# Key copies moved from VectorE to ScalarE, behind ScalarE's evacuation of the keys

## The chip, the cores and the metric

One Trainium2 chip, all eight of its NeuronCores in use. Each core works on 4 of the 32 batches and nothing passes between cores. The metric is the device time of one execution, in microseconds, of the slowest core.

## What is computed

Two layers. Each is a cross attention of 100 queries (width 128, 16 heads of 8) to 1444 context rows (width 96), added to `x` through a tanh gate, and then an expert layer, added through another gate.

```python
x = x + tanh(g_xattn[0]) * xattn(layernorm(x), ctx, Wq, bq, Wk, bk, Wv, bv, Wo, bo)   # keys: ctx @ Wk + bk
x = x + tanh(g_ffn[0])   * experts16(layernorm(x))        # attention inside, 16 experts
x = x + tanh(g_xattn[1]) * xattn(layernorm(x), ctx, ...)
x = x + tanh(g_ffn[1])   * top2_of_8_experts(x)
```

## The kernel before

Batches and layers make 8 passes on each core (j = 0 to 7: layer j // 4, batch j % 4). The main block is a software pipeline over steps -2 to 8 (`STEPS`), each cut into 48 slots of time (`UNITS`: 12 tiles of keys by 4 groups of heads). In step n, PE, ACT and DVE do the scores, the exponentials and the weighing of the values of pass n, once in each slot; beside that the same step does the later parts of the preparation of pass n + 1 (the values "V", the rest of the products "M", the row maxima "T") and the earlier ones of pass n + 2 (the keys "K", the queries "X" and "Q", the first products "N"), and finishes pass n - 1 ("O", "A", "W") and the expert layer of earlier batches ("FX" to "FO", "RX", "RL"). Steps -2 and -1 have no scores; the keys are made in steps -2 to 5.

Everything that is not a score goes through four PSUM buffers, `slot0` to `slot3`, in one fixed order for all engines (`OTHERS`, `TURN`): PE's n-th filling of a slot waits until the filling four places before it was read (`slot_read`). Each engine has its instructions in order of the 48 slots, so one that waits holds all behind it on its engine. ACT does in each slot first the exponential of the scores (L637; PE may be three ahead of it, `NE`), then what the table puts there.

The keys of a pass are made in three thirds (`CUT`: 484, 480 and 480 columns), "K" 0, 1 and 2, in slots 5, 6 and 10 (16 later in step -1). PE multiplies (L952), and ACT evacuates with the bias into `k32`, 128 partitions by 1444 columns of f32 (L572, `evacuate`). DVE's `high_keys` (L700 to L711, in slots 6, 9 and 12) then makes of each third

- `k_r`, which PE multiplies with the spread queries `Qm` to find each row's maximum (L963): a rounded copy of thirds 0 and 1 (L710), and for the last third the difference of thirds 2 and 1 (L707), so that one product gives the maximum of two thirds: ACT evacuates its positive part (L617, `over`), and DVE adds it to the product of third 1 while it takes the maximum (L727). DVE takes the maximum of third 0 by itself (L723);
- `ks[:, 0]`, the bf16 copy (L711, `k_hi`), from which POOL makes the other two bf16 parts by three subtractions for each third (L512, L514, L517, `split_keys`). SP writes all three to a scratch tensor in HBM (`kscr`, L463, `k_out`), and reads them back into `Kp` (L457) for the scores.

The first write of a pass to `ks[:, 0]` waits for `k_out` of the pass before (L704), as the buffer is single. `k_r` has two buffers. SP issues in order: pass n's pack, the shift rows (`mscr`), the queries, and then the write of the keys; POOL spreads the queries (L525) before it splits the keys in passes 0 and 1, and behind it in later ones.

Of the kernel before, what the change touches and what calls it, by code (L numbers as in the profile page):

```python
# [18 lines left out]
ALU, ACT, AX = mybir.AluOpType, mybir.ActivationFunctionType, mybir.AxisListType  # L19
# [27 lines left out]
CUT = [0, 484, 964, NK]  # L47
NTH = len(CUT) - 1
NPAIR = CUT[3] - CUT[2]
assert CUT[2] - CUT[1] == NPAIR  # L50
DIFF, PLAIN, BASE = range(NTH)
THIRD_OF = {DIFF: 2, PLAIN: 0, BASE: 1}
# [81 lines left out]
def prep(step):  # L134

    return step + 2 if 0 <= step + 2 < PASSES else None
# [6 lines left out]
def main(step):  # L143
    return step if 0 <= step < PASSES else None
# [6 lines left out]
def gated_batch(step):  # L151

    return step - 1 if 0 <= step - 1 < B else None
# [6 lines left out]
def routed_batch(step):  # L160
    return step - 1 - B if 0 <= step - 1 - B < B else None
# [33 lines left out]
def key_split_at(step, i):  # L195
    return K_SPLIT_AT[i] + (SECOND_LATER if step == STEPS[1] else 0)
# [7 lines left out]
def slot_number(step, kind, i):  # L204
    return TURN[step, kind, i] % NSLOT


def slot_count(step, kind, i):

    return TURN[step, kind, i] // NSLOT + 1  # L210


def rounded(ap):
    return ap.bitcast(F32R)
# [90 lines left out]
def pipeline(nc, env, ap, moe_w):  # L305
# [9 lines left out]
    k32, kr, ks = env["k32"], env["kr"], env["ks"]  # L315
# [3 lines left out]
    with st:  # L319
# [7 lines left out]
        k_r, Qm = env["k_r"], env["Qm"]  # L327
# [36 lines left out]
        k_hi, k_round, k_res, k_split, k_out = (sem(n) for n in ("k_hi", "k_round", "k_res", "k_split", "k_out"))  # L364
        qx_ok, q_split, q_out, qm_ok = (sem(n) for n in ("qx_ok", "q_split", "q_out", "qm_ok"))
        m_ready, m_split, m_out = (sem(n) for n in ("m_ready", "m_split", "m_out"))
# [16 lines left out]
        def wait_read(eng, step, kind, i=0):  # L383
            eng.wait_ge(slot_read[slot_number(step, kind, i)], slot_count(step, kind, i))

        def now_read(ins, step, kind, i=0):
            ins.then_inc(slot_read[slot_number(step, kind, i)], 1)
# [53 lines left out]
        with nc.Block() as block:  # L441
# [121 lines left out]
            def _(act):  # L563
                def evacuate(step, kind, i):
                    src, done = slot_of(step, kind, i), None
                    j = INDEX[kind](step)
# [54 lines left out]
                                                    accum_out=rsum[:, 0:1])  # L621
                    if done is not None:
                        now_read(done, step, kind, i)

                act.wait_ge(w_in, W_LOADS)
                for step in STEPS:
# [38 lines left out]
            def _(dve):  # L665
# [20 lines left out]
                def begin(name, stage):  # L686
                    under_way.append((name, stage))
# [9 lines left out]

                NEEDED = {"X": "queries", "FX": "tokens", "RX": "tokens", "FL": "norms", "FA": "pairs"}

                def high_keys(step, i):  # L700
                    j = prep(step)
                    wait_read(dve, step, "K", i)
                    if i == 0 and j >= 1:
                        dve.wait_ge(k_out, 16 * j)  # L704
                    third = slice(CUT[i], CUT[i + 1])
                    if i == THIRD_OF[DIFF]:
                        nc.vector.tensor_tensor(rounded(k_r[:, j % 2, third]), k32[:, third], k32[:, CUT[1]:CUT[2]],  # L707
                                                ALU.subtract).then_inc(k_round, 1)
                    else:
                        nc.vector.tensor_copy(rounded(k_r[:, j % 2, third]), k32[:, third]).then_inc(k_round, 1)  # L710
                    nc.vector.tensor_copy(ks[:, 0, third], k32[:, third]).then_inc(k_hi, 1)  # L711

                def maximum(step, kind, n):
                    i, part = n // NTH, n % NTH
# [98 lines left out]
                def normalise_gated(b):  # L813

                    if b >= 1:
                        dve.wait_ge(xs_ok, XS_PARTS * b)
                    last = yield from layer_norm(nc, linked, x_sb[:, cols(b, D)], fxn[:], ln_work)
                    last.then_inc(fx_ok, 1)

                def gated_norms(b):  # L820

                    yield from linked(nc.vector.scalar_tensor_tensor(ss[:], rstd[:], rstd[:, 0:1], mv[:, 1:2], ALU.mult, ALU.mult))
                    yield from linked(nc.vector.tensor_scalar(ss[:], ss[:], ROOT_SCALE * D, ROOT_SCALE * 1e-24, ALU.mult, ALU.max))
                    yield from inverse_root(nc, linked, frs[:], ss[:], root_bits[:], root_t[:])
# [13 lines left out]
                def direction_norms():  # L838

                    dve.wait_ge(sim_sum, 1)  # L840
                    yield from linked(nc.vector.tensor_scalar(ssq[:], o_ps[:, 0:FE], 1e-24, ROOT_SCALE, ALU.max, ALU.mult))
                    nc.vector.memset(o_ps[:], 0.0).then_inc(sums_clear, 1)

                def normalise_directions():

                    yield from inverse_root(nc, linked, sim_r[:], ssq[:], sim_bits[:], sim_t[:])
                    yield from linked(nc.vector.tensor_tensor(sim_n, sim_n, sim_r[:], ALU.mult))
                    dve.wait_ge(gates_ok, 2)
                    yield from linked(nc.vector.tensor_scalar_add(gs, gs, 1.0))
                    yield from linked(nc.vector.reciprocal(gs, gs))  # L850
# [61 lines left out]
                for step in STEPS:  # L912
                    for s in range(UNITS):
                        if s == LN_AT and step == STEPS[1]:
                            begin("directions", direction_norms())
                        if s == LN_AT and main(step) == 0:
                            begin("directions", normalise_directions())
                        if s == LN_AT and gated_batch(step) is not None:
                            begin("tokens", normalise_gated(gated_batch(step)))
                            begin("norms", gated_norms(gated_batch(step)))  # L920
                        if s == LN_AT and routed_batch(step) is not None:
                            begin("tokens", normalise_routed(routed_batch(step)))
                        if s == RWD_AT and expert_batch(step) is not None:
                            begin("pairs", weigh_pairs(step))
                        if s == GATE_AT and gated_batch(step) is not None:
                            begin("weights", weigh(step))
                        if s == ROUTE_AT and routed_batch(step) is not None and step < STEPS[-1]:
                            begin("weights", route_batch(step))
                        if s == LNQ_AT and prep(step) is not None and step > STEPS[0]:
                            begin("queries", normalise_queries(step))  # L930
                        for i in range(NTH):
                            if s == key_split_at(step, i) and prep(step) is not None:
                                high_keys(step, i)
                        for kind, i in users_at(step, s):

                            if kind in NEEDED:
                                finish(NEEDED[kind])
                            use(step, kind, i)
                        advance(PACE)
# [474 lines left out]
```

## Time and profile before

| what | value |
|---|---|
| median of 3 runs | 528.18 us (526.59 to 529.08) |
| the profiled execution | 524.56 us |
| its span on the slowest core (core 0) | 522.7 us |
| spans of the eight cores | 516.6 to 522.7 us |
| busy on core 0: PE, DVE, ACT, POOL | 440.1, 348.6, 303.3, 151.5 us |
| share of the span | 84%, 67%, 58%, 29% |
| granted clock of TensorE, mean over core 0 | 0.929 |

Busy times are sums over a span of several regimes: steps -2 and -1 (to 59 us), which have no scores; steps 0 to 7 (59 to about 440 us); and the last expert layer, which makes no keys. So the shares say little on which engine ends a stretch. That is read from the waits, which name the releaser, and from the timeline at the place in question.

### The profile page before, as it was taken

How to read it: one execution, taken by the hardware profiler on the slowest of the kernel's cores; microseconds unless marked ns; L12 is line 12 of the kernel's file. 1: busy time of each engine (PE TensorE's matmuls, PEld its weight loads, DVE VectorE, ACT ScalarE, POOL GpSimd, SP SyncE). 2: the span in 40 equal slices, each digit the busy share in tenths (PEclk: the TensorE clock that was granted, in tenths of full speed). 3: DMA queues.
4: the chain of work that ended last, by engine and by line, in shares of the span. 5: the costliest groups of instructions: out<-in, count | busy, mean ns of one | idle time of the engine just before them, and what ended most of it. 6: DMA issues, size and time to landing. Idle time of an engine off the chain costs nothing. (4 is left out here: it accounts for less than half of the span.)

```text
span 522.7 us, 13785 instructions; the slowest of 8 cores (516.6 to 522.7 us)
## 1 busy us (share of the span) xinstructions
PE 440.1 (84%) x5222; PEld 326.1 (62%) x5222; DVE 348.6 (67%) x980; ACT 303.3 (58%) x692; POOL 151.5 (29%) x127
## 2 busy tenths in 40 slices
PE   1594879898799979989798979998989787699996
PEld 0262457666576757777676757676666454577774
DVE  3898586776955897388738794678755203695663
ACT  0352576775666676468546766578768486363331
POOL 1635380161502522161306150432000040144510
PEclk9997598997999998999799989999989879599999
DMA  8959674275049103930175006900771940000000
GB/s 182 235 125 159 122 129 64 71 133 87 2 115 163 13 3 102 144 46 3 64 130 96 3 3 153 135 4 3 169 120 57 320 129 1 1 1 2 0 0 18
DMA packets 19008, 43.15 MB, mean 83 GB/s; under 512 B 4823, under 2 KB 5879, under 8 KB 18815
## 3 DMA queue, kind: packets, MB, share of 16 engines
q1 hardware_dynamic: 18943, 42.27, 39.6%
q8 instruction: 43, 0.70, 0.7%
q14 instruction: 22, 0.18, 0.2%
HBM read 32.04 MB, written 10.08 MB: 81 GB/s over the span
## 5 line engine op out<-in xcount | busy, mean ns | idle before, releaser
L637 ACT ACTIVATE probs<-scores 128x400 f32<-128x400 f32 (+1 forms) x384 | 177.4, 506 | 83.0 <-PE scores L1043 81.9
L963 PE MATMUL slot<-k_r,Qm 128*128 128x480 f32 (+1 forms) x312 | 142.4, 494 | 10.5 <-DVE k_r L707 4.7
L1043 PE MATMUL scores<-Qp,Kp 99*128 99x200 bf16 (+1 forms) x768 | 125.7, 263 | 8.3 <-ACT probs L637 6.1
L723 DVE TENSOR_REDUCE mx<-slot 128x1 f32<-128x484 f32 x104 | 68.4, 658 | 65.2 <-PE slot L963 64.8
L1043 PEld LDWEIGHTS scores<-Qp,Kp 99*128 99x128 bf16 (+1 forms) x768 | 61.3, 106 | 55.4 <-issue 24.8
L1057 PE MATMUL o_ps<-probs,V 128*9 128x100 f32 (+1 forms) x3072 | 90.2, 261 | 1.1 <-issue 1.1
L1057 PEld LDWEIGHTS o_ps<-probs,V 128*9 128x9 f32 (+1 forms) x3072 | 65.2, 94 | 20.5 <-issue 9.6
L963 PEld LDWEIGHTS slot<-k_r,Qm 128*128 128x128 f32 x312 | 63.0, 209 | 22.6 <-issue 8.6
L617 ACT ACTIVATE over<-slot 128x480 f32<-128x480 f32 x104 | 59.9, 576 | 21.8 <-PE slot L963 21.6
L727 DVE CUSTOM_DVE_ANT_0 over<-slot,over 128x480 f32<-128x480 f32 x104 | 67.8, 652 | 3.3 <-PE slot L963 2.9
L512 POOL TENSOR_TENSOR key_space<-key_space 128x480 f32<-128x480 f32 (+1 forms) x24 | 27.0, 1127 | 118.4 <-DVE key_space L711 118.4
L525 POOL TENSOR_TENSOR Qm<-q,columns 128x1600 fp32r<-128x1600 f32 x8 | 23.0, 2872 | 110.5 <-DVE q L754 110.5
L952 PE MATMUL slot<-ctx,wkv 96*128 96x480 f32 (+1 forms) x48 | 25.8, 625 | 11.0 <-PEq L399 11.0
L957 PE MATMUL slot<-wkv,ctx 96*128 96x128 f32 (+1 forms) x192 | 31.3, 288 | 4.0 <-DVE mx L723 4.0
L1207 ACT ACTIVATE silu<-clip 128x400 f32<-128x400 f32 x33 | 17.7, 536 | 25.9 <-DVE clip L1254 25.8
L957 PEld LDWEIGHTS slot<-wkv,ctx 96*128 96x128 f32 (+1 forms) x192 | 28.6, 196 | 6.5 <-DVE mx L723 4.6
L579 ACT ACTIVATE V<-slot 128x256 f32<-128x256 f32 (+1 forms) x48 | 18.8, 392 | 19.7 <-PE slot L957 19.7
L517 POOL TENSOR_TENSOR key_space<-key_space 128x480 bf16<-128x480 f32 (+1 forms) x24 | 28.6, 1192 | 1.9
L514 POOL TENSOR_TENSOR key_space<-key_space 128x480 bf16<-128x480 f32 (+1 forms) x24 | 27.0, 1125 | 0.0
L1172 PE MATMUL y_ps<-hT,key_space 128*128 128x400 f32 x64 | 27.0, 508 | 0.0
L1267 DVE TENSOR_TENSOR hT<-silu,up_ps 128x400 f32<-128x400 f32 x29 | 16.5, 570 | 10.6 <-PE up_ps L1088 9.2
L572 ACT ACTIVATE key_space<-slot,columns 128x480 f32<-128x480 f32 (+1 forms) x24 | 15.8, 662 | 10.9 <-PE slot L952 10.8
(227 smaller groups left out, 616.0 us busy)
## 6 DMA issues: line engine op xcount, KB each, us to landing
kscr<-key_space SPq DMA_DIRECT2D x8, 1083.0 KB, 6.9
Kp<-kscr SPq DMA_DIRECT2D x8, 1083.0 KB
Kp<-kscr SPq DMA_DIRECT2D x8, 722.0 KB
expert_space<-in_f_wgu SPq DMA_DIRECT2D x1, 4096.0 KB, 17.8
Kp<-kscr SPq DMA_DIRECT2D x8, 361.0 KB
ctx<-in_ctxT SPq DMA_DIRECT2D x4, 541.5 KB, 18.3
expert_space<-in_f_w SPq DMA_DIRECT2D x1, 2048.0 KB, 21.7
Qp<-qscr SPq DMA_DIRECT2D x8, 150.0 KB
```

What stands on the lines that cost most here:

```text
L512: nc.gpsimd.tensor_tensor(kr[:, third], k32[:, third], ks[:, 0, third], ALU.subtract).then_inc(k_res, 1)
L514: nc.gpsimd.tensor_tensor(ks[:, 1, third], k32[:, third], ks[:, 0, third], ALU.subtract).then_inc(k_res, 1)
L517: nc.gpsimd.tensor_tensor(ks[:, 2, third], kr[:, third], ks[:, 1, third], ALU.subtract).then_inc(k_split, 1)
L617: done = nc.scalar.activation(over[:, (MT * j + tile) % 2, :], src[:, 0:NPAIR], ACT.Relu)
L637: nc.scalar.activation(probs[0:w, n % NP_], scores[0:w, n % NE, 0:QW], ACT.Exp).then_inc(exped, 1)
L723: now_read(nc.vector.tensor_reduce(mx[:, 0, i:i + 1], src[:, 0:CUT[1]], AX.X, ALU.max), step, kind, n)
L727: now_read(nc.vector.tensor_tensor_reduce(more, src[:, 0:NPAIR], more, 1.0, -3.0e38, ALU.add, ALU.max, mx[:, 1, i:i + 1]), step, kind, n)
L957: last = nc.tensor.matmul(slot[0:KW[t], c:c + D], ctx_sb[:, j % B, KS[t]:KS[t] + KW[t]], wv_sb[:, j // B, :], start=True, stop=True)
L963: last = nc.tensor.matmul(slot[:, 0:CUT[part + 1] - CUT[part]], rounded(Qm[:, j % 2, cols(i // NTH, P)]), rounded(k_r[:, j % 2, CUT[part]: ...
L1043: last = nc.tensor.matmul(scores[0:KW[n], unit % NE, cols(a, 2 * NQ)], Kp[0:ROWS + SH, nb, g, KS[n]:KS[n] + KW[n]], Qp[0:ROWS + SH, nb, co ...
L1057: last = nc.tensor.matmul(o_ps[32 * a:32 * a + HD + 1, cols(q, NQ)], V[0:KW[n], j % 2, n, 4 * q + a, :], probs[0:KW[n], unit % NP_, cols(a ...
L1172: nc.tensor.matmul(y_ps[:, 0:TOK], sdn if e == E else wdn[:, e, c, :], hT[:, k % NB, :], start=(k == 0), stop=(k == NC - 1)).then_inc(down ...
```

## The change

ACT gets `round_keys`, which it runs right behind its evacuation of each third: it waits for its own evacuation (`slot_read`), makes the bf16 copy, and for thirds 0 and 1 the rounded copy. The waits for `k_out` and, for `k_r`, for the maxima of two passes before (`m_ready`, which DVE met by its order) are now ACT's. DVE keeps only the difference, in slot 12, which waits for thirds 1 and 2 and for the two rounded copies.

```diff
                     if done is not None:
                         now_read(done, step, kind, i)
+                    if kind == "K":
+                        round_keys(step, j, i)
+
+                def round_keys(step, j, i):
+
+                    third = slice(CUT[i], CUT[i + 1])
+                    wait_read(act, step, "K", i)
+                    if i == 0 and j >= 1:
+                        act.wait_ge(k_out, 16 * j)
+                    nc.scalar.activation(ks[:, 0, third], k32[:, third], ACT.Copy).then_inc(k_hi, 1)
+                    if i != THIRD_OF[DIFF]:
+                        if i == 0 and j >= 2:
+                            act.wait_ge(m_ready, j - 1)
+                        nc.scalar.activation(rounded(k_r[:, j % 2, third]), k32[:, third], ACT.Copy).then_inc(k_round, 1)
...
-                def high_keys(step, i):
-                    j = prep(step)
-                    wait_read(dve, step, "K", i)
-                    if i == 0 and j >= 1:
-                        dve.wait_ge(k_out, 16 * j)
-                    third = slice(CUT[i], CUT[i + 1])
-                    if i == THIRD_OF[DIFF]:
-                        nc.vector.tensor_tensor(rounded(k_r[:, j % 2, third]), k32[:, third], k32[:, CUT[1]:CUT[2]],
-                                                ALU.subtract).then_inc(k_round, 1)
-                    else:
-                        nc.vector.tensor_copy(rounded(k_r[:, j % 2, third]), k32[:, third]).then_inc(k_round, 1)
-                    nc.vector.tensor_copy(ks[:, 0, third], k32[:, third]).then_inc(k_hi, 1)
+                def key_differences(step):
+                    j, third = prep(step), slice(CUT[2], CUT[3])
+                    wait_read(dve, step, "K", 1)
+                    wait_read(dve, step, "K", THIRD_OF[DIFF])
+                    dve.wait_ge(k_round, NTH * j + 2)
+                    nc.vector.tensor_tensor(rounded(k_r[:, j % 2, third]), k32[:, third], k32[:, CUT[1]:CUT[2]],
+                                            ALU.subtract).then_inc(k_round, 1)
...
-                        for i in range(NTH):
-                            if s == key_split_at(step, i) and prep(step) is not None:
-                                high_keys(step, i)
+                        if s == key_split_at(step, THIRD_OF[DIFF]) and prep(step) is not None:
+                            key_differences(step)
```

ACT's instructions at the start of step -2, before and with the change. `key_space<-slot` is the evacuation, `key_space<-key_space` the bf16 copy, `k_r<-key_space` the rounded copy, and `xqT` the normalised queries, from which PE makes the first queries.

```order
L572 ACTIVATE key_space<-slot,columns 128x484
L572 ACTIVATE key_space<-slot,columns 128x480
L585 ACTIVATE xqT<-slot 128x100
L572 ACTIVATE key_space<-slot,columns 128x480
L617 ACTIVATE over<-slot 128x480 x4
```

```order
L572 ACTIVATE key_space<-slot,columns 128x484
L633 ACTIVATE key_space<-key_space 128x484
L637 ACTIVATE k_r<-key_space 128x484
L572 ACTIVATE key_space<-slot,columns 128x480
L633 ACTIVATE key_space<-key_space 128x480
L637 ACTIVATE k_r<-key_space 128x480
L585 ACTIVATE xqT<-slot 128x100
L572 ACTIVATE key_space<-slot,columns 128x480
L633 ACTIVATE key_space<-key_space 128x480
L617 ACTIVATE over<-slot 128x480 x4
```

Four copies now stand ahead of `xqT`, and a fifth ahead of the first `over`.

ACT's instructions of slots 5 to 12 of a step with expert work (steps 2 to 5), before and with the change. `probs` are the exponentials, and `prT` is what PE waits for before its product L1013 of the expert layer.

```order
L637 ACTIVATE probs<-scores 128x400
L572 ACTIVATE key_space<-slot,columns 128x484
L637 ACTIVATE probs<-scores 128x400
L572 ACTIVATE key_space<-slot,columns 128x480
L637 ACTIVATE probs<-scores 128x400
L617 ACTIVATE over<-slot 128x480
L605 ACTIVATE prT<-slot 100x100
L637 ACTIVATE probs<-scores 128x400 x3
L572 ACTIVATE key_space<-slot,columns 128x480
```

```order
L572 ACTIVATE key_space<-slot,columns 128x484
L633 ACTIVATE key_space<-key_space 128x484
L637 ACTIVATE k_r<-key_space 128x484
L651 ACTIVATE probs<-scores 128x400
L572 ACTIVATE key_space<-slot,columns 128x480
L633 ACTIVATE key_space<-key_space 128x480
L637 ACTIVATE k_r<-key_space 128x480
L651 ACTIVATE probs<-scores 128x400
L617 ACTIVATE over<-slot 128x480
L605 ACTIVATE prT<-slot 100x100
L651 ACTIVATE probs<-scores 128x400 x3
L572 ACTIVATE key_space<-slot,columns 128x480
```

Four copies now stand between the first evacuation and `over` and `prT`, with two exponentials among them.

DVE's instructions in the same slots 9 to 12, before and with the change.

```order
L889 TENSOR_TENSOR expert_space<-slot,rwd 100x1024
L710 CAST k_r<-key_space 128x480
L711 CAST key_space<-key_space 128x480
L727 ISA over,mx<-slot,over 128x480
L727 ISA mx 128x1
L778 TENSOR_TENSOR gated<-slot,rows 100x128
L780 SCALAR_TENSOR_TENSOR x_sb<-gated,tg,x_sb 100x128
L707 TENSOR_TENSOR k_r<-key_space 128x480
L711 CAST key_space<-key_space 128x480
```

```order
L898 TENSOR_TENSOR expert_space<-slot,rwd 100x1024
L736 ISA over,mx<-slot,over 128x480
L736 ISA mx 128x1
L787 TENSOR_TENSOR gated<-slot,rows 100x128
L789 SCALAR_TENSOR_TENSOR x_sb<-gated,tg,x_sb 100x128
L719 TENSOR_TENSOR k_r<-key_space 128x480
L732 TENSOR_REDUCE mx<-slot 128x1
```

Two copies are gone ahead of the maximum L727 (now L736), and one behind the difference L707 (now L719).

## Rows read from the trace of the kernel before

**Rows 1.** Waits of PE, whole span: waited for, us in total, times, longest.
```profile
PE slot L967 <- DVE mmax L731: 20.1, 7, 5.9
PE scores L1043 <- ACT probs L637: 6.1, 11, 3.4
PE slot L963 <- DVE k_r L707: 4.7, 1, 4.7
PE slot L1018 <- DVE mx L727: 3.0, 4, 0.8
```

**Rows 2.** Groups of instructions by form, ACT: busy us, mean ns, idle before.
```profile
L572 ACT ACTIVATE key_space<-slot,columns 128x480 f32<-128x480 f32 x16 | 10.6, 661 | 8.4 <-PE slot L952 8.3
L1224 ACT ACTIVATE xc_hi<-xc 128x400 fp32r<-128x400 f32 x7 | 3.8, 539 | 8.1 <-DVE xc L1275 8.0
L658 ACT ACTIVATE k_r<-expert_space 128x256 fp32r<-128x256 f32 x1 | 0.4, 417 | 3.7 <-DMA expert_space<-in_f_wgu 3.7
```

**Rows 3.** The same view, DVE.
```profile
L711 DVE CAST key_space<-key_space 128x480 bf16<-128x480 f32 x16 | 14.6, 911 | 0.0
L710 DVE CAST k_r<-key_space 128x484 fp32r<-128x484 f32 x8 | 3.3, 407 | 3.9 <-DMA kscr<-key_space 2.4 <-ACT key_space L572 1.5
```

**Rows 4.** Timeline, start: start us, duration, operation, [idle before].
```profile
14.33 1.22 ACT L572 ACTIVATE key_space<-slot,columns 128x484 f32<-128x484 f32 x2
15.44 0.25 ACT L585 ACTIVATE xqT<-slot 128x100 f32<-128x100 f32 x1
16.53 0.32 DVE L754 TENSOR_SCALAR q<-slot,columns 128x100 f32<-128x100 f32 x1
22.84 5.25 PE L963 MATMUL slot<-k_r,Qm 128*128 128x480 f32 x12 [4.70 <-DVE k_r L707]
```

**Rows 5.** Timeline, step -1.
```profile
37.66 0.66 ACT L572 ACTIVATE key_space<-slot,columns 128x484 f32<-128x484 f32 x1 [0.91 <-PE slot L952]
38.74 1.27 SPq L457 DMA_DIRECT2D Kp<-kscr  x2
39.60 0.56 ACT L617 ACTIVATE over<-slot 128x480 f32<-128x480 f32 x1
44.42 0.32 DVE L754 TENSOR_SCALAR q<-slot,columns 128x100 f32<-128x100 f32 x1
50.90 0.37 PE L967 MATMUL slot<-ident,mmax 128*13 128x128 f32 x1 [5.86 <-DVE mmax L731]
```

**Rows 6.** Timeline, step 0 (three rows) and step 1 (the last).
```profile
64.27 0.67 ACT L572 ACTIVATE key_space<-slot,columns 128x484 f32<-128x484 f32 x1 [0.39 <-PE slot L952]
66.44 0.41 DVE L710 CAST k_r<-key_space 128x484 fp32r<-128x484 f32 x1 [2.40 <-DMA kscr<-key_space]
78.91 0.71 PE L957 MATMUL slot<-wkv,ctx 96*128 96x128 f32 x4 [2.95 <-DVE mx L723]
120.76 1.06 PE L957 MATMUL slot<-wkv,ctx 96*128 96x128 f32 x4 [1.09 <-DVE mx L723]
```

**Rows 7.** Timeline, step 4, which stands for steps 2 to 5.
```profile
274.67 0.66 ACT L572 ACTIVATE key_space<-slot,columns 128x484 f32<-128x484 f32 x1 [0.28 <-PE slot L952]
276.24 0.66 ACT L572 ACTIVATE key_space<-slot,columns 128x480 f32<-128x480 f32 x1 [0.52 <-PE slot L952]
277.21 0.31 PE L980 MATMUL slot<-ident,heads 100*128 100x100 f32 x1 [0.49 <-DVE mx L727]
277.64 0.27 ACT L605 ACTIVATE prT<-slot 100x100 f32<-100x100 f32 x1
278.85 0.31 PE L1013 MATMUL slot<-v,prT 100*100 100x64 f32 x2
279.69 1.22 DVE L889 TENSOR_TENSOR expert_space<-slot,rwd 100x1024 f32<-100x1024 f32 x1
282.18 0.56 PE L1018 MATMUL slot<-ident,expert_space 100*128 100x100 f32 x4 [0.75 <-DVE mx L727]
286.20 1.99 PE L1023 MATMUL slot<-expert_space 128*100 128x128 f32 x16 [0.77 <-DVE mx L723]
```

## Prediction

> **What bounds the kernel now.** I read the waits of each engine first, then the groups by form for prices, then the timeline where keys are made. PE is the engine to follow. Its largest wait is for the row maxima, 20.1 us in 7 times; it waited once, 4.7 us, for the difference of the first keys, and for ACT's exponentials only 6.1 us in 11 [rows 1]. So there are two regimes. In steps -2 and -1 DVE and ACT are a chain and PE idles: 4.70 us before the first product [rows 4], 5.86 us before the first transposed maxima [rows 5]. What comes later on that chain comes later at the end. From step 0 on PE sets the pace, and DVE holds it at a few places behind the keys: in each of four steps (2 to 5) by 0.49, 0.75 and 0.77 us [rows 7], in step 0 by up to 2.95 and in step 1 by 1.09 us at its largest [rows 6].
>
> **Prices.** A copy in ACT from SBUF to SBUF is not in the keys' code before, but two forms of the same kind are: 417 ns at 256 columns, 539 at 400 [rows 2]. That is 0.85 ns a column, so 607 ns at 480. By "VectorE: DVE Perf Modes", the section on the TRN2 errata, of the Trainium skill, such an instruction takes 224 cycles plus one per column at 1.2 GHz, an estimate of 587 ns; the trace is near it. Two evacuations of about 661 ns each end 1.22 us after the first began [rows 2, 4], so a start follows a start by 0.56 us, 0.1 less than the duration; copies in a row cost about 0.50 each. The first copy of a third must also see the evacuation's end, which forgoes that 0.1, and some 0.05 for the signal: 0.15. A third with two copies holds ACT 1.15 us longer, the last third 0.65: 2.95 a pass, 23.6 us over 8 passes. DVE loses 16 copies L710 of 0.41 us (6.5 us; eight of them in [rows 3], the others are alike), and 24 copies L711: 14.6 us for 16, and 8 of 0.41, 3.3 [rows 3]; in all 24.4 us. The 16 average 911 ns because many of them stand against POOL's subtractions; alone they take about what L710 takes. So the work is moved at par: what decides is where each engine was late.
>
> **The start (step -2).** Four copies stand ahead of `xqT` on ACT, which began at 15.44 [rows 4]: +2.3 us. Behind it come, with nothing between that could absorb it, PE's query product, DVE's `q` (16.53), POOL's spreading, DVE's query parts and the difference L707, which PE waits for [rows 4]. The DVE copies that are gone stood ahead of `q`, in time that DVE had to spare. **+2.3**; bounds 2.0 (copies at 0.43) and 2.6.
>
> **Step -1.** ACT's first evacuation ends at 38.33; `k_out` is there only when SP can go on to read the scratch, at 38.74 [rows 5]. So ACT waits 0.4, does two copies, and again two behind the next evacuation, before `over` (39.60 before, now near 42.0). PE's fillings stand behind ACT's unread slots, four places back, so the values and the third evacuation come over 2 us later; its copy adds 0.65 ahead of the next `over` and `xqT`. In all ACT has 0.4 + 2.95 = 3.35 us more; idle gaps of 0.4 to 0.9 us between its evacuations (0.91 before the first) [rows 5] take up some 0.85. DVE's `q` goes from 44.42 to 46.9, and everything from there to the maxima, for which PE waits 5.86 us, is DVE's own chain. DVE's five removed copies (2.0 us) help only where DVE isn't waiting for `over`. **+2.5**; bounds 1.3 (3.35 less all of DVE's 2.0) and 3.35.
>
> **Step 0.** DVE waited 2.40 us here for `k_out` before it could copy, until 66.44; ACT's first evacuation ends at 64.94 [rows 6]. Now ACT holds that wait, and behind it is not DVE's slack but the exponentials: 1.5 us of wait and four copies (2.3), so that PE gets its tenth score some 2.8 us later. But DVE, which before made PE wait 2.95 us at 78.91 [rows 6], is rid of its wait and of five copies, of which two or three stood against POOL. I take most of it as given back: **+0.6**; bounds -0.8 and +2.8.
>
> **Step 1.** ACT's wait for `k_out` is short here; PE is held about 1.2 us by the later exponential, and the wait of 1.09 us for DVE [rows 6] and smaller ones shrink. **-0.4**; bounds -1.4 and +1.2.
>
> **Steps 2 to 5.** In step 4 the evacuations had 0.28 and 0.52 us of idle ahead of them [rows 7]; the second gap goes into the first two copies, the other two are all delay, and `prT` moves from 277.64 to about 279.7. PE's product with it moves from 278.85 to 280.0. DVE's 1.22 us instruction behind it [rows 7] then ends near 281.6, and as no copies stand between it and the next maximum, PE's transposes come at about 282.5, against 282.18: the 1.1 us lost are nearly won back by the waits of 0.49 and 0.75 that vanish. Further on DVE has the last bf16 copy less, and PE's product at 286.20, which waited 0.77 us for DVE, starts near 285.7. **-0.5** a step, **-2.0** for four; bounds +1.1 a step (nothing won back, +4.4) and -2.0 a step (all three waits gone and no delay from ACT, -8.0).
>
> **Sum.** 2.3 + 2.5 + 0.6 - 0.4 - 2.0 = +3.0 us. On the profiled execution, 524.56, that is 527.6; it lies 3.6 under the median of the runs shown, 528.18, on which the change gives 531.2. From 380 us on no keys are made; there and in the long waits for the maxima (20.1 us), which stand behind the queries' parts and not behind the keys, I expect nothing.
>
> **Rivals.** (1) *Faster: DVE's relief is what counts.* From step 0 on the waits for DVE behind the keys vanish, and ACT, busy 58%, takes the copies in its idle time. For it: ACT waits much for PE, and DVE's copies are stretched by POOL. Against: the order puts exponentials and `prT` right behind the copies. It gives 4 x 2.0 + 2.95 + 1.09 = 12 us less, against 4.8 more at the start: 7 us faster, 521; if half of it comes, 527. It decides once ACT's copies delay PE by under 0.3 us a step. "Perfetto Trace Analysis" in the Trainium skill, on scalar and DVE operations, holds that a copy is faster on DVE in a fast mode but may be worth moving to ScalarE when DVE is saturated; at 67% busy DVE is so only in places, and that rule would give this rival's time. (2) *Clearly slower: ACT's lag is not won back.* The start's 4.8, 2.8 in step 0, 1.2 in step 1 and 1.1 in each of four steps: +13 us, 541; with half of the later part, 537. For it: an instruction late on ACT delays slot reads, exponentials and transposes alike. (3) *No change:* DVE's five copies in step -1 are worth their 2.0 us and ACT's idle gaps take more than I gave them, so that the start costs 3 and later steps return it: 528.
>
> **How the numbers follow.** A measurement of this kernel can tell about 0.5%, 2.6 us: faster is under 525.5, slower over 530.8. My forecast has 0.47 (529.5 to 533.5, of which 0.33 lies above 530.8), rival 1 0.15, rival 2 0.16, rival 3 0.22. So slower 0.49, same 0.36, faster 0.15. The range leaves out the whole of rivals 1's and 2's far ends: 525.5 to 537.
>
> **What would show it.** In the new profile: ACT's copies near 0.6 us, 40 of them; first product near 25.1 instead of 22.84, first transposed maxima near 55.7 instead of 50.90; ACT waiting about 1.5 us for the scratch write in step 0; PE's waits at L1018 and L1023 for DVE mostly gone, and a wait for ACT ahead of L1013 in their place; the distance from step 2's first key evacuation to step 5's shorter by 1 to 2 us. The forecast is wrong if the first maxima move by under 3 us, or if that distance shrinks by over 4 us or grows.

## The result and the profile after

The change makes the kernel a little faster. The median of 14 runs is 525.44 us (523.08 to 530.4), against 527.13 us (526.25 to 529.13) for 14 runs of the kernel before. The ratio is 0.9961 with an interval of 0.9943 to 0.9978, so about 2.0 us less. Executions come in two states, the rarer one some per cent slower whatever the kernel; ratios, and the times of the experiments below, are of the faster state alone (527.01 us of the 14 is the other). The prediction had 531.2 us, slower. The profiled execution took 523.71 us against 524.56; its slowest core is core 6, span 521.9 us, and the eight spans go from 514.3 to 521.9.

ACT's copies by form in the trace after (busy us, mean ns, idle before):

```profile
L633 ACT ACTIVATE key_space<-key_space 128x480 bf16<-128x480 f32 x16 | 9.7, 603 | 0.5
L633 ACT ACTIVATE key_space<-key_space 128x484 bf16<-128x484 f32 x8 | 4.9, 607 | 4.9 <-DMA kscr<-key_space 4.8
L637 ACT ACTIVATE k_r<-key_space 128x484 fp32r<-128x484 f32 x8 | 4.7, 591 | 0.0
L637 ACT ACTIVATE k_r<-key_space 128x480 fp32r<-128x480 f32 x8 | 4.7, 587 | 0.0
```

There are 40 of them at about 0.6 us, as priced. Behind the first of a pass ACT now also waits for the scratch write, 4.8 us in two waits. PE's waits after, core 6, which answer to [rows 1] (those are of core 0; on core 6 before, the wait for exponentials was 6.6 us and the others were the same):

```profile
PE slot L975 <- DVE mmax L740: 20.7, 7, 5.9
PE scores L1051 <- ACT probs L651: 11.5, 13, 3.5
...
PE slot L1021 <- ACT over L617: 5.1, 4, 1.3
PE slot L971 <- DVE k_r L719: 4.7, 1, 4.7
```

The waits of [rows 7] for DVE, in all three places, are gone. In their place in steps 2 to 5 stands one new wait, for ACT, 1.3 us in each of four steps: it is the wait ahead of the experts' product, since PE's instruction there needs `over` read and `prT` made. The profile names `over`, but `prT` ended last, 0.1 us ahead of PE's start. The wait for exponentials grew from 6.6 to 11.5 us on this core, and 5.1 of the 11.5 lie in step 0. So PE's largest waits changed engine, and from the waits alone it could not be said whether the sum fell.

The timeline at the start, core 6 (start us, duration, operation, idle before):

```profile
14.85 0.67 ACT L572 ACTIVATE key_space<-slot,columns 128x484 f32<-128x484 f32 x1
15.54 0.61 ACT L633 ACTIVATE key_space<-key_space 128x484 bf16<-128x484 f32 x1
16.06 0.59 ACT L637 ACTIVATE k_r<-key_space 128x484 fp32r<-128x484 f32 x1
...
25.62 4.84 PE L971 MATMUL slot<-k_r,Qm 128*128 128x480 f32 x11 [4.70 <-DVE k_r L719]
...
49.54 0.32 DVE L763 TENSOR_SCALAR q<-slot,columns 128x100 f32<-128x100 f32 x1
...
56.02 0.37 PE L975 MATMUL slot<-ident,mmax 128*13 128x128 f32 x1 [5.87 <-DVE mmax L740]
```

Copies in a row start 0.52 us apart. The first product came at 25.62 us and the first maxima are transposed at 56.02; on core 6 before they were at 23.48 and 51.23 (22.84 and 50.90 on core 0, [rows 4, 5]). Core by core the first product moved by 1.5 to 3.0 us, 2.2 in the median, and the first maxima by 3.9 to 4.8, 4.2 in the median.

Step 4, core 6, against [rows 7]:

```profile
275.35 0.66 ACT L572 ACTIVATE key_space<-slot,columns 128x484 f32<-128x484 f32 x1 [0.28 <-PE slot L960]
277.24 0.31 PE L988 MATMUL slot<-ident,heads 100*128 100x100 f32 x1
277.44 0.65 ACT L572 ACTIVATE key_space<-slot,columns 128x480 f32<-128x480 f32 x1
279.96 0.25 ACT L605 ACTIVATE prT<-slot 100x100 f32<-100x100 f32 x1
280.31 0.36 PE L1021 MATMUL slot<-v,prT 100*100 100x64 f32 x2 [1.27 <-ACT over L617]
280.71 1.23 DVE L898 TENSOR_TENSOR expert_space<-slot,rwd 100x1024 f32<-100x1024 f32 x1 [0.90 <-PE slot L1021]
282.56 0.56 PE L1026 MATMUL slot<-ident,expert_space 100*128 100x100 f32 x4
```

Read it from the pass's first evacuation (L572), so that what happened in other steps drops out: the heads are transposed 1.89 us behind it (before 2.54), the experts' product is 4.96 behind (before 4.18), DVE's multiplication 5.36 (before 5.02), the experts' transposes 7.21 (before 7.51). So ACT's lag of 0.78 us at the product is 0.34 one instruction later, and a gain after that. These distances are the same within 0.02 us on all eight cores and in each of steps 2 to 5, so here one execution is enough to read from.

To see the whole execution, I took marks from each trace: T is the transposition of the first maxima, S the first score, and then one matmul that recurs in every step (the first transposition of `oT`). Medians over the eight cores, in us, worked out from the start times in the traces:

```
                    T     T to S  step 0  step 1  step 2  step 3  step 4  step 5
before              50.9   8.1    48.0    55.2    55.6    56.0    55.6    43.6
after               55.2   6.2    48.0    55.0    54.4    54.6    54.3    42.4
difference          +4.3  -1.9     0.0    -0.2    -1.2    -1.4    -1.3    -1.2
```

"Step n" here is the distance between two such marks, the first of them beginning at S. The differences sum to -2.9 us, against -2.0 timed; the early steps scatter (before, step 0 took 46.5 to 50.0 us on the eight cores, step 1 54.2 to 56.2), so a median there is good to about half a microsecond. The table says where the time is: the first maxima are 4.3 us late, 1.9 of that is gone at the first score, and steps 2 to 5 give back 5.1 us.

The prediction had also named a distance, from the first key evacuation of step 2 to that of step 5. It is 163.6 us in the median of the cores, against 167.35 before: 3.7 us less, where 1 to 2 was expected and over 4 would have been a sign of being wrong. The first maxima moved by more than the 3 us of the other sign. So neither sign showed that the forecast was wrong: neither looked at the stretch between the first maxima and the first score.

### The profile page after: what moved, and what is told of

Same layout as the page of the kernel before. It is cut to its first block and busy times, and to the rows that moved or that the text cites. A ratio compares the mean times of both kernels' runs of the same rounds, so it can differ in the third digit from the quotient of the medians.

```text
span 521.9 us, 13793 instructions; the slowest of 8 cores (514.3 to 521.9 us)
## 1 busy us (share of the span) xinstructions
PE 435.4 (83%) x5222; PEld 322.2 (62%) x5222; DVE 325.5 (62%) x940; ACT 321.7 (62%) x732; POOL 150.9 (29%) x127
## 5 line engine op out<-in xcount | busy, mean ns | idle before, releaser
L971 PE MATMUL slot<-k_r,Qm 128*128 128x480 f32 (+1 forms) x312 | 140.7, 490 | 10.3 <-DVE k_r L719 4.7
L1051 PE MATMUL scores<-Qp,Kp 99*128 99x200 bf16 (+1 forms) x768 | 124.4, 260 | 13.3 <-ACT probs L651 11.5
L1051 PEld LDWEIGHTS scores<-Qp,Kp 99*128 99x128 bf16 (+1 forms) x768 | 60.1, 104 | 61.0 <-ACT probs L651 24.3
L736 DVE CUSTOM_DVE_ANT_0 over<-slot,over 128x480 f32<-128x480 f32 x104 | 67.8, 652 | 12.1 <-PE slot L971 10.4
L960 PE MATMUL slot<-ctx,wkv 96*128 96x480 f32 (+1 forms) x48 | 27.6, 664 | 11.5 <-PEq L399 11.5
L965 PE MATMUL slot<-wkv,ctx 96*128 96x128 f32 (+1 forms) x192 | 29.8, 277 | 1.7 <-ACT over L617 1.1
L965 PEld LDWEIGHTS slot<-wkv,ctx 96*128 96x128 f32 (+1 forms) x192 | 27.2, 186 | 3.8 <-ACT over L617 1.4
L572 ACT ACTIVATE key_space<-slot,columns 128x480 f32<-128x480 f32 (+1 forms) x24 | 15.8, 659 | 8.1 <-PE slot L960 8.1
```

What stands on the lines that cost most here:

```text
L736: now_read(nc.vector.tensor_tensor_reduce(more, src[:, 0:NPAIR], more, 1.0, -3.0e38, ALU.add, ALU.max, mx[:, 1, i:i + 1]), step, kind, n)
L960: last = nc.tensor.matmul(slot[:, 0:CUT[i + 1] - CUT[i]], wk_sb[:, j // B, :], ctx_sb[:, j % B, CUT[i]:CUT[i + 1]], start=True, stop=True)
L965: last = nc.tensor.matmul(slot[0:KW[t], c:c + D], ctx_sb[:, j % B, KS[t]:KS[t] + KW[t]], wv_sb[:, j // B, :], start=True, stop=True)
L971: last = nc.tensor.matmul(slot[:, 0:CUT[part + 1] - CUT[part]], rounded(Qm[:, j % 2, cols(i // NTH, P)]), rounded(k_r[:, j % 2, CUT[part]: ...
L1051: last = nc.tensor.matmul(scores[0:KW[n], unit % NE, cols(a, 2 * NQ)], Kp[0:ROWS + SH, nb, g, KS[n]:KS[n] + KW[n]], Qp[0:ROWS + SH, nb, co ...
```

## The experiments

Ratios are against the kernel before, timed beside each on the same chip. In them one function decides who makes which copy: `what` is "high" for the bf16 copy and "round" for the rounded one, j is the pass and i the third. Each engine has a semaphore of its own for each sort, and whoever reads the keys waits for the right one. With a function that is always true the kernel is the changed one. The edits below are edits of that function, where nothing else is said.

### Where in the run the change helps

```diff
 def on_act(j, i, what):
-    return True
+    return j >= 2
```

> ACT makes the copies of passes 2 to 7 only; DVE those of passes 0 and 1 (steps -2 and -1), as before. Theory A (the start loses, steps 2 to 5 win by DVE's vanished waits): first maxima as before the change, 4 to 5 us earlier than with the whole change; step 0 loses 1 to 2 us, steps 2 to 5 win 1.1 us each; in all 3 to 5 us faster than the kernel before, about 2 us faster than the whole change. Rival B (the start's delay costs nothing, since the transfer of the shift rows then runs free of other traffic): within 1 us of the whole change.

522.61 us, ratio 0.9898 (0.9861 to 0.9935). That is 3.3 us less than the changed kernel by the ratios, whose intervals don't overlap, so rival B is out. With the first two passes left to DVE, the first maxima are back at 51.1 us, and steps 2 to 5 keep their gain (54.3, 54.4, 54.3 and 42.4 us).

```diff
-    return True
+    return j < 2
```

> The complement: ACT makes the copies of passes 0 and 1 only. Theory A: first maxima 4 to 5 us later, first scores about 2 to 2.5 us later, and the whole 2 us slower than the kernel before. Rival B: 0 to 1 us slower.

529.38 us, ratio 1.0027 (0.9994 to 1.0059). This is the complement. Its time, 1.4 us more by the ratio, decides neither for the 2 us of theory A nor for the 0 to 1 of rival B; the marks say more. The first maxima come at 54.8 us, 3.9 late, but the first score only 2.0 late (T to S is 6.2 us against 8.1). Steps 2 to 5 are as before to 0.1 us. So the start's cost, all of which I had counted as lasting, is halved between the maxima and the first score.

```diff
-    return True
+    return j >= 4
```

> ACT makes the copies of passes 4 to 7 only (steps 2 to 5, those with expert work). Theory A: as the kernel before up to step 2, then PE's waits for DVE of 0.49, 0.75 and 0.77 us gone and one of 1.3 us for ACT in their place, 1.1 us less a step, 4 to 4.5 us faster in all. Rival C (the gain sits in steps 0 and 1, where POOL's subtractions stand against DVE's copies): 1 to 2 us faster.

522.0 us, ratio 0.9899 (0.9867 to 0.9932), the same as from pass 2 on. The keys of passes 4 to 7 are made in steps 2 to 5, and these alone give the whole gain, 1.2 to 1.7 us a step.

### What part of the copies helps

```diff
-    return True
+    return j >= 4 and what == "high"
```

> In steps 2 to 5 ACT makes the bf16 copies alone, DVE keeps the rounded ones. Theory A: ACT's lag ahead of the expert product is halved (0.65 us a third, not 1.15), DVE keeps 0.8 us of the 3.1 a pass; PE's wait for ACT ahead of that product under 0.5 us, waits for DVE of 0.2 to 0.5 at two places; 1.0 to 1.6 us less a step, 4 to 6 us faster in all. Rival D (what counts is how many copies leave DVE): 0.7 us a step, 3 us faster.

520.82 us, ratio 0.9872 (0.9833 to 0.9911). Steps 2 to 5 take 53.8, 53.7, 54.2 and 41.9 us, 7.2 less than before. PE's waits in it:

```profile
PE slot L1066 <- DVE mx L775: 1.7, 4, 0.4
...
PE slot L1028 <- DVE mx L775: 0.7, 4, 0.2
```

No wait for `over` is left among its larger ones; the waits for DVE are shorter than before (1.7 us against the 3.0 of [rows 1], and 0.2 against 0.49 a step at the heads). Moving the bf16 copies alone did at least as well as moving all. Among the bf16 copies are those that stood against POOL's subtractions. In step 4 before, two took 0.41 and 0.40 us, and the third, beside POOL, took 1.30 (core 0):

```profile
283.91 1.40 POOL L517 TENSOR_TENSOR key_space<-key_space 128x480 bf16<-128x480 f32 x1
284.27 1.30 DVE L711 CAST key_space<-key_space 128x480 bf16<-128x480 f32 x1
```

### ACT's cost and DVE's relief, each alone

Both from pass 4 on. In the first kernel nobody makes the copies: the bf16 copy of pass 3 and the rounded ones of passes 2 and 3 stay in their buffers and are used again, and POOL and DVE wait for the evacuations instead. In the second DVE makes all copies as before and ACT makes them too, where the change has them (the rounded ones go where DVE's difference overwrites them, and DVE writes behind ACT; in the rows DVE loses no time by that).

```diff
+                    if j >= 4 and i != THIRD_OF[DIFF]:
+                        return
...
-                    if not by_act(j, i, "high"):
+                    if not by_act(j, i, "high") and j < 4:
                         nc.vector.tensor_copy(ks[:, 0, third], k32[:, third])
```

> From pass 4 on nobody makes the copies of thirds 0 to 2 (DVE keeps the difference; POOL and PE use what earlier passes left there), so this leaves out part of the computation. It is DVE's relief without ACT's cost. Theory A: PE's three waits for DVE a step are gone and no wait for ACT comes: 1.8 to 2.2 us less a step than before in steps 2 to 5, 7 to 9 us in all. Rival D (relief is worth its copies' 3 us a pass): 3 us a step, 12 us in all.

519.98 us, ratio 0.9854 (0.9822 to 0.9885). Steps 2 to 5 are shorter by 1.7, 1.5, 1.8 and 1.6 us, 6.6 in all, somewhat under the expected size. One wait of 0.58 us stayed, at the heads: as POOL need not wait for a copy here, it began 0.74 us behind the first evacuation (before 1.98), and DVE's multiplication for the heads took 1.02 us beside it, not 0.29. So this kernel is DVE's relief with POOL moved forward.

```diff
+                    if j >= 4:
+                        wait_read(act, step, "K", i)
...
+                        nc.scalar.activation(ks[:, 0, third], k32[:, third], ACT.Copy).then_inc(spare, 1)
+                        if i != THIRD_OF[DIFF]:
...
+                            nc.scalar.activation(rounded(k_r[:, j % 2, last]), k32[:, CUT[i]:CUT[i] + NPAIR], ACT.Copy).then_inc(spare, 1)
```

> From pass 4 on ACT makes five copies a pass as in the change, but DVE makes its own as well, so it is ACT's cost without DVE's relief. Theory A: a wait of PE for ACT of 0.9 to 1.3 us ahead of the expert product, of which the later waits for DVE give back part; 0 to 0.8 us more a step than before, at most 3 us slower in all. Rival E (ACT's lag adds in full to every step): 1.2 us or more a step, 5 us slower.

529.0 us, ratio 1.0022 (1.0007 to 1.0038). Steps 2 to 5 are longer by 0.7, -0.1, 0.7 and 0.3 us, 1.6 in all: 0.4 a step. The wait for ACT is 0.62 us, under the 0.9 to 1.3 expected. The two effects nearly add up: -6.6 + 1.6 = -5.0, and the change has -5.1. In this kernel, core 2, step 4:

```profile
280.26 0.30 PE L1043 MATMUL slot<-ident,heads 100*128 100x100 f32 x1 [0.49 <-DVE mx L790]
...
282.34 0.25 ACT L630 ACTIVATE prT<-slot 100x100 f32<-100x100 f32 x1
...
282.69 0.36 PE L1076 MATMUL slot<-v,prT 100*100 100x64 f32 x2 [0.62 <-ACT over L642]
283.09 1.23 DVE L952 TENSOR_TENSOR expert_space<-slot,rwd 100x1024 f32<-100x1024 f32 x1 [0.25 <-PE slot L1076]
...
285.57 0.56 PE L1081 MATMUL slot<-ident,expert_space 100*128 100x100 f32 x4 [0.50 <-DVE mx L790]
```

PE's waits for DVE stay (0.49 and 0.50; before 0.49 and 0.75), and the wait for ACT is on top of them. Each kernel's step 4 as distances from its pass's first evacuation, worked out from such rows, with what the prediction's times of step 4 come to:

```
us behind the first evacuation   before   cost    relief   after   bf16 only   predicted
                                          alone   alone            (e4)
heads transposed (PE)             2.54    2.54    2.62     1.89     2.22         -
prT (ACT)                         2.97    4.62    2.96     4.61     3.62        5.0
experts' product (PE)             4.18    4.97    4.26     4.96     3.98        5.3
multiplication (DVE)              5.02    5.37    5.11     5.36     4.71        5.7
experts' transposes (PE)          7.51    7.85    6.95     7.21     6.87        7.8
last product (PE)                11.53   11.89   10.05    10.38     9.97       11.0
```

At the last product the effects add up to 0.02 us: 0.36 and -1.48 make -1.12, and the change has -1.15 a step, 4.6 of the 5.1 us. ACT's copies put the product 0.8 us back, but only 0.35 of it reaches DVE's multiplication, because before, the product ended 0.5 us ahead of it. What DVE did in that time is in the rows, of core 0 in the kernel before and then with the relief alone:

```profile
279.12 0.66 DVE L723 TENSOR_REDUCE mx<-slot 128x1 f32<-128x484 f32 x1 [1.16 <-PE slot L963]
```

```profile
273.60 0.31 PE L1069 MATMUL slot<-v,prT 100*100 100x64 f32 x2
273.87 0.66 DVE L779 TENSOR_REDUCE mx<-slot 128x1 f32<-128x484 f32 x1 [1.31 <-PE slot L1019]
274.45 1.21 DVE L945 TENSOR_TENSOR expert_space<-slot,rwd 100x1024 f32<-100x1024 f32 x1
```

DVE was making the maximum of a third, for whose product it had waited 1.16 us for PE. Its own copies are not the reason: without them (relief alone) the same maximum stands there, and the product again ends 0.5 us ahead of the multiplication. In the change the product comes later than that maximum, and DVE waits for it. Behind the multiplication ACT's lag stays 0.35, and DVE's relief takes 1.5 off. With the bf16 copies alone ACT's lag is small, and PE, freed earlier of DVE, reaches the product even 0.2 us sooner than before; its last product is 0.4 us ahead of the change's, on every core.

### Why the late maxima cost only half

Between T and S lie DVE's split of the maxima, their transfer to a scratch tensor (L480), the transfer back into `Qp` (L482) and the first score. Before and after on core 0:

```profile
53.30 0.32 SPq L480 DMA_DIRECT2D mscr<-mT  x1
53.90 3.35 PE L963 MATMUL slot<-k_r,Qm 128*128 128x480 f32 x7 [0.46 <-DVE mx L723]
57.35 0.24 SPq L482 DMA_DIRECT2D Qp<-mscr  x1
59.06 0.49 PE L1043 MATMUL scores<-Qp,Kp 99*128 99x200 bf16 x2 [1.82 <-DMA Qp<-mscr]
```

```profile
57.18 0.33 SPq L480 DMA_DIRECT2D mscr<-mT  x1
57.78 3.35 PE L971 MATMUL slot<-k_r,Qm 128*128 128x480 f32 x7 [0.47 <-DVE mx L732]
58.53 0.24 SPq L482 DMA_DIRECT2D Qp<-mscr  x1
60.94 0.56 PE L1051 MATMUL scores<-Qp,Kp 99*128 99x200 bf16 x2
```

The second issue waits for the first transfer: 4.05 us before, 1.35 after (2.6 to 4.4 on the eight cores before, 1.3 to 1.9 after). That is 2.7 us, yet the first score gains only 1.9 of it. Before, PE had finished the seven products that stand ahead of the score in its order and sat idle for `Qp`, 1.82 us; after, it came to the score straight from those products, and the transfer was not what it waited for. So the slack ahead of the first score was that idle time of PE's, and the transfer's own was partly hidden behind the products.

The windows view of core 0 says what lay on the DMA engines (window, its us, busy of PE, PEld, DVE, ACT and POOL with counts, clock, DMA share, GB/s), before and then after:

```profile
50.00:53.00 3.00, 2.10 (x6) 1.54 (x6) 2.31 (x7) 0.57 (x1) 3.00 (x3) 0.50 1.07 187
53.00:55.00 2.00, 1.54 (x4) 0.79 (x3) 2.00 (x6) 0.57 (x1) 1.92 (x3) 0.50 0.68 76
55.00:57.00 2.00, 2.00 (x6) 1.19 (x4) 1.88 (x6) 1.03 (x2) 1.92 (x3) 0.50 0.16 28
```

```profile
53.00:55.00 2.00, 0.23 (x2) 0.16 (x2) 1.59 (x4) 0.00 (x0) 1.92 (x3) 0.50 1.05 166
55.00:57.00 2.00, 2.00 (x6) 1.39 (x5) 1.72 (x4) 0.57 (x1) 2.00 (x2) 0.50 0.42 46
57.00:59.00 2.00, 1.53 (x4) 0.86 (x4) 2.00 (x6) 0.57 (x1) 1.92 (x3) 0.50 0.06 14
```

In both kernels the read of the first pass's keys, 2.2 MB in three transfers, is what fills the DMA engines, from their issue (38.74 before [rows 5], 40.51 after) to about 56 us. Before, the 9.8 KB of the maxima were sent at 53.30 into that stream; after, they were sent at 57.18, when it was over. To test this, the read was cut to 64 of the 1444 columns for pass 0 (this leaves out a part of the computation: the first pass's other keys are a constant).

```diff
                         src = kscr[nb, 0:count, :, 0:NK].rearrange("t (r g) n -> (t r) g n", g=PAIRS)
-                        sp.dma_start(Kp[r:r + count * 2 * HD, nb, :, :], src).then_inc(pack_in[nb], 16)
+                        dst = Kp[r:r + count * 2 * HD, nb, :, :]
+                        if j == 0:
+                            src, dst = src[:, :, 0:64], dst[:, :, 0:64]
+                        sp.dma_start(dst, src).then_inc(pack_in[nb], 16)
```

First with DVE making all copies, then with ACT making those of the first two passes, both with POOL filling `Kp` ahead of its other work:

> The kernel before, but of pass 0's keys only 64 of 1444 columns are read back into Kp (the rest is set to zero once, by POOL at the start of step -2), so this leaves out part of pass 0's scores. It tests why the first scores come only 2 us later when the first maxima come 4 us later. Theory A (the 10 KB transfer of the shift rows stands behind 2.2 MB of keys in the DMA engines until about 56 us, whenever it is issued): from the first transposed maxima to the first score 6.0 to 6.5 us instead of 8.1. Rival B (that stretch follows the clock of TensorE or something else): 8 us as before.

> The same small pack, with ACT making the copies of passes 0 and 1. Theory A: the same 6.0 to 6.5 us from the first maxima to the first score, so that the whole delay of the maxima, 3.9 to 4.8 us, now arrives at the first score. Rival B: the first score is again only about 2 us later than in the run without ACT's copies.

These gave 530.17 and 531.39 us in one execution each, with the kernel before at 527.44. They did not tell the theories apart as they were meant to. POOL's filling delayed the start, so that the maxima came at 56.8 us without ACT's copies, already later than the stream's end in the kernel before; T to S was 6.2 in both. What they do show is that without the stream the start's lateness arrives at the first score in full: ACT's copies moved T by 1.9 us (3.9 to 4.8 were expected) and S by 1.9. So the test was made again, with ACT filling `Kp` while the first inputs load, and DVE making all copies:

> The small pack again (64 of 1444 columns of pass 0's keys; part of pass 0's scores is left out), with Kp cleared by ACT while the inputs load, so that the first maxima come at about 51 to 52 us, when in the kernel before the pack still fills the DMA engines. Theory A (the shift rows stand behind the pack): 6.0 to 6.5 us from the first transposed maxima to the first score. Rival B (that stretch is long for any other reason when it begins at 51 us): 8 us.

The maxima came at 51.5 us, as early as before, and T to S is 6.2 us instead of 8.1. On core 0:

```profile
53.95 0.32 SPq L513 DMA_DIRECT2D mscr<-mT  x1
55.29 0.24 SPq L515 DMA_DIRECT2D Qp<-mscr  x1
```

1.34 us with the DMA engines nearly idle, at the point of the run at which it took 4.05 with the stream; on all eight cores it is 1.3 to 1.4. That settles it: the small transfer waited for the large one, and ACT's lateness was partly laid over that wait. The one execution took 527.17 us beside 527.4, although its first score is 1.4 us earlier; steps 0 and 1 were 1.2 us longer in it. With one execution I leave open why.

### Versions with the bf16 copies alone

```diff
-    return True
+    return j >= 3 and what == "high"
```

> ACT makes the bf16 copies of passes 3 to 7, DVE all else. Theory A: as the run with bf16 copies from pass 4 on, and in step 1 another 0.7 to 1.5 us less, since there too POOL's subtractions stand against two bf16 copies on DVE: 1.3% to 1.6% faster than the kernel before. If POOL's contention is not what makes the bf16 copies dear, nothing is added.

```diff
-    return True
+    return j >= 2 and what == "high"
```

> ACT makes the bf16 copies of passes 2 to 7, so that in step 0 it is ACT that waits for the scratch write, 1.4 us or more, with the exponentials behind it. Theory A: step 0 gets 0 to 1.5 us longer than with DVE's copies there (the wait, less DVE's relief), the rest as from pass 3 on: 0 to 1.5 us slower than that run. Rival F (DVE's relief outweighs the wait): 1 us or more faster.

```diff
-    return True
+    return j >= 3 and what == "high" and i >= 1
```

> As from pass 3 on, but DVE keeps the bf16 copy of third 0, which it makes before POOL begins, at 0.4 us. Theory A: DVE's part of each step is 0.3 to 0.4 us more and ACT's 0.65 less; PE's small waits for DVE behind the first third come back (0.5 us at the transposes of the heads), and the time is within 1 us of the run with all three thirds.

They gave 522.11 us, 0.9893 (0.9862 to 0.9923); 520.63 us, 0.9874 (0.9850 to 0.9898); and 520.69 us, 0.9874 (0.9861 to 0.9888). The first missed what was expected of it: pass 3's copies, made in step 1, brought nothing on top of those of passes 4 to 7 (step 1 took 55.8 us, against 55.2 before, which is within the scatter). The second and third came 1.5 and 1.4 us under the first, where 0 to 1.5 more and at most 1 either way had been expected; the intervals overlap, so neither theory of theirs is decided. All intervals of the four bf16 versions overlap, so I can't rank them (e4 is the fourth); each beats the changed kernel by 0.7 to 0.9 points, about 3.6 to 4.7 us, with intervals that don't meet its own.

## Why the prediction was wrong

**Right.** The prices: copies at 587 to 607 ns, where 607 had been worked out at 480 columns; 24.0 us in all, where 23.6 were given. "VectorE: DVE Perf Modes" of the Trainium skill, the section on the TRN2 errata, gave an estimate of 587 ns, and these copies lie from it up to my row. The first product moved by 2.2 us in the median of the cores (2.3 forecast), and the first maxima by 4.3 us between the medians and 4.8 on core 6 (4.8 forecast). PE's waits for DVE in [rows 7] went, and the wait for ACT ahead of the experts' product came. Step 1 (-0.4 forecast, -0.2 measured) and step 0 (+0.6, 0.0) are small. The 46.9 us given for `q` left out the start's 2.3, which the sum has; it came at 48.29 on core 0. In step 0 two errors cancelled: ACT waited 2.8 us (core 0) and 4.3 (core 6) for the scratch write where I gave 1.5, and PE 3.7 and 5.1 us for exponentials, yet the wait of 2.95 us for DVE went all but 0.2, and steps of equal length remained; that the term came out near is luck.

**The step that failed first: "What comes later on that chain comes later at the end."** The start's +2.3 and +2.5 were added as they stood. They reached the first maxima, and 1.9 of the 4.3 us went between there and the first score (e2, e9). I followed the chain through DVE to the maxima and stopped at the first matmul behind PE's idle. The next link was a transfer, 4.05 us before, and the same form takes 1.34 to 1.36 us in the seven later steps of that trace. Comparing them would have shown that the link was long for a reason of its own, and PE's wait of 1.82 us for `Qp` at the first score, also in the kernel before, was the size of what could be absorbed. With T itself 0.5 under the forecast, the start's term is 2.4 us too high.

**The term that was mis-sized: steps 2 to 5.** -2.0 forecast, -5.1 measured. I had the product 1.15 us later and the last product 0.5 sooner, so 1.65 won back between. At the last product the relief alone is worth 1.5 us a step (e7), near what I had, but the cost alone is 0.36 (e8), not 1.15. Of the difference, some 0.35 is in ACT's copies: `prT` came 4.6 us behind the first evacuation, not 5.0. The rest is that the product before ended 0.5 us ahead of DVE's multiplication, as DVE was at a maximum. That half microsecond of the lag was free, and I charged it. So the last product came 1.15 us sooner and not 0.5, which is 2.6 of the 3.1 us; the other 0.5 lie outside that stretch or in the scatter. The first of the three waits (0.49 us at the heads) went too, but nothing of it arrived: PE was 0.65 us sooner at the heads and then waited 1.27 us for ACT.

Rival 1 had named the direction, "DVE's relief is what counts", with 0.15. Its -2.0 a step was near the -1.65 of relief, its condition (ACT's cost under 0.3 us a step) was nearly met at 0.4, and its +4.8 at the start halved. Rival 2, ACT's lag not won back, is out: it charged 1.1 us a step, and even without any relief it is 0.4. Rival 3, no change, was off by 2.0 us and had the start at 3 with later steps returning just that; they returned 5.1. "Perfetto Trace Analysis" in the Trainium skill, on scalar and DVE operations, says that moving some work to ScalarE may make sense when DVE is saturated. Here DVE was 67% busy and the move paid, since DVE held PE at three places in a step. And e3 beside e4 narrows it: with the rounded copies moved too, nothing was added. That the bf16 copies pay because one in each step stands beside POOL's work (1.30 us instead of 0.40) is my reading of the rows; no run moved that one alone.

Of the 5.8 us between 531.2 and 525.4, 1.05 is the median of before, which was lower in the larger set of runs. The other 4.7 (+3.0 forecast, -1.7 between the medians) stand against 2.4 from the start, 3.1 from steps 2 to 5 and 0.4 from steps 0 and 1 by the marks, 5.9 in all; the 1.2 between I take for the scatter named next.

**Open.** The sum of the marks (-2.9 us) and the timed difference (-2.0, by the interval 1.2 to 3.0) agree only within what one execution of each kernel allows. How much of the first score's lateness reaches the end was not measured by itself: e2 has it 2.0 us late at S and 1.4 us in time, with an interval from -0.3 to 3.1, while the changed kernel and e1, which also differ in the copies of passes 0 and 1 alone, lie 3.3 us apart. Why e4 gains more than the relief alone at the last product (-1.57 against -1.48) was not tested; POOL's earlier start in e7 is one candidate.

## What to carry to other kernels

Follow a late chain to its next transfer, and compare that transfer's time with the same form elsewhere in the run: if it is longer there, lateness ahead of it is partly free, up to what the engine behind it idles for it. When work moves between engines at par, price the delay at the first instruction of the other engine behind it, not at the moved work's end: that engine may be busy with something else just then, and that much of the delay is free. And try the smaller move first, here of the bf16 copies, some of which met POOL's work: 10 to 18 of them gained more than all 40.

## What the runs showed of the hardware

- A bf16 copy of 480 columns took DVE 0.40 us alone and 1.30 us beside POOL's subtractions; ACT took 0.60 or 0.61 us in each of its 24 on core 0, POOL's work beside them or not.
- A transfer of 9.8 KB took 4.05 us from its issue to the next issue while a transfer of 2.2 MB was running out, and 1.34 us with the DMA engines under 7% busy (core 0).
- ACT starts an independent instruction before the last one ends: copies of 0.60 us start 0.52 us apart, but the copy that reads an evacuation's result starts 0.69 us after an evacuation of 0.67.
